# Splitting the scan's result in one piece instead of four, and a matrix product issued in two steps instead of one

## The diff under test

Two things change. In `mm2_group` the 24 matmuls of one group are recorded as two steps: the 16 that read `xh`, and the 8 that read `xl`. Both write the same accumulator. And the split of the scan's result, before in four pieces of 512 columns (three recorded ahead of the output store and of the last two scans, the fourth after them), becomes one piece of 2048 columns, recorded after the last two scans.

```diff
         def mm2_group(c, i, n):
...
-            combos = [(xh, wch, xhk, "wch"), (xh, wcl, xhk, "wcl"),
-                      (xl, wch, xlk, "wch")]
             nmm = 3 * NDT
-            items = []
             idx = 0
-            for (ht, wt, hk_, wk_) in combos:
-                for k in range(NDT):
...
-                    idx += 1
-            P.step_multi("tensor", items)
+            for combos in ([(xh, wch, xhk, "wch"), (xh, wcl, xhk, "wcl")],
+                           [(xl, wch, xlk, "wch")]):
+                items = []
+                for (ht, wt, hk_, wk_) in combos:
+                    for k in range(NDT):
...
+                        idx += 1
+                P.step_multi("tensor", items)
...
-        def h_split_g(c, g):
+        def h_split(c):
             p = c & 1
             vhk = f"vh{p}"
             xhk, xlk = f"xh{p}", f"xl{p}"
-            sl = slice(g * 512, (g + 1) * 512)
-            P.step("scalar", lambda e, pp=p, s=sl: e.copy(xh[pp][:, s], vh[pp][:, s]),
+            P.step("scalar", lambda e, pp=p: e.copy(xh[pp][:], vh[pp][:]),
                    reads=[vhk], writes=[xhk])
-            P.step("gpsimd", lambda e, pp=p, s=sl: e.tensor_tensor(
-                xl[pp][:, s], vh[pp][:, s], xh[pp][:, s], OP.subtract),
+            P.step("gpsimd", lambda e, pp=p: e.tensor_tensor(
+                xl[pp][:], vh[pp][:], xh[pp][:], OP.subtract),
                 reads=[vhk, xhk], writes=[xlk])
...
-            if k < NCH:
-                h_split_g(k, 0)
-                h_split_g(k, 1)
-                h_split_g(k, 2)
             if 2 <= k:
                 y_store(k - 2)
             if k < NCH:
                 scan_j(k, 6)
                 scan_j(k, 7)
-                h_split_g(k, 3)
+                h_split(k)
```

More of the change, by code:

```diff
@@ L384, in mm2_group @@
             bk = (i * 2 + n) % 2
-            xhk, xlk, Ak, Bk = f"xh{p}", f"xl{p}", f"A{p}", f"B{p}"
-            stk = f"stats{p}"
-            sc = sc_of(p)
-            combos = [(xh, wch, xhk, "wch"), (xh, wcl, xhk, "wcl"),
-                      (xl, wch, xlk, "wch")]
+            xhk, xlk = f"xh{p}", f"xl{p}"
             nmm = 3 * NDT
-            items = []
             idx = 0
-            for (ht, wt, hk_, wk_) in combos:
-                for k in range(NDT):
[L395 to L402, removed]
-                    idx += 1
-            P.step_multi("tensor", items)
+            for combos in ([(xh, wch, xhk, "wch"), (xh, wcl, xhk, "wcl")],
[3 more added lines that the diff above has]
+                    for k in range(NDT):
+                        items.append((lambda e, ii=i, nn=n, kk=k, b=bk, hh=ht,
+                                      ww=wt, pp=p, st=(idx == 0),
+                                      sp=(idx == nmm - 1): e.matmul(
+                            psm2[b][:, 0:512],
+                            hh[pp][:, kk * CT + ii * 128: kk * CT + (ii + 1) * 128],
+                            ww[:, kk * D + nn * 512: kk * D + (nn + 1) * 512],
+                            start=st, stop=sp),
+                            [hk_, wk_], [f"psm2{bk}"]))
+                        idx += 1
+                P.step_multi("tensor", items)
         def mm2_evac(c, i, n):
```

## The program it belongs to

```python
lam = sigmoid(log_lambda_raw)
values = (1 - lam) * (x @ Wb.T + bb)          # product mm1
h[t] = lam * h[t-1] + values[t]               # the scan over the rows
out = h @ Wc.T + bc                           # product mm2
z = layernorm(out + x) * gamma + beta
x1 = layernorm(x + z)
# the second layer: rows of x1 and columns of rhs are rounded to int8 steps
acc = q_x1 @ q_rhs                            # product mm3
y = layernorm(x1 + acc * x1_scale * rhs_scale)
```

## Baseline

| | |
|---|---|
| Time, median of 2 runs | 2845.43 us (2837.21 to 2853.64) |
| The profiled execution's own time | 2811.3 us |
| Its span in the profile (slowest core, core 3) | 2809.5 us |
| Busy: PE (TensorE matmul) | 1841.6 us, 66% |
| Busy: ACT (ScalarE) | 1091.7 us, 39% |
| Busy: DVE (VectorE) | 884.6 us, 31% |
| Busy: POOL (GpSimd) | 619.8 us, 22% |
| Chain that ended last, shares by engine | PE 40%, ACT 24%, DVE 13%, issue 13%, POOL 7%, DMA 2% |
| PE waited at line 373 for ACT's line 378 | 232.3 us in 38 waits |

### One profiled run, no edit

The page is one execution under the profiler, slowest core; times in us unless marked ns, Lnnn a source line. Parts: engine busy times, 40 slices in busy tenths (PEclk is TensorE's granted clock), DMA queues, the critical chain, the costliest instruction groups (busy, mean ns, idle before and its releaser), DMA issues.

```text
span 2809.5 us, 32977 instructions; the slowest of 8 cores (2779.6 to 2809.5 us)
## 1 busy us (share of the span) xinstructions
PE 1841.6 (66%) x11392; PEld 1170.2 (42%) x11392; DVE 884.6 (31%) x1898; ACT 1091.7 (39%) x1829; POOL 619.8 (22%) x360
## 2 busy tenths in 40 slices
PE   0358776667776666677766666677766666677741
PEld 0135444444543444444543444444533444444420
DVE  1212233333233333333233333333333333333322
ACT  2122344434333444434333444443343444443333
POOL 0001222212222222112222222122222222122220
PEclk9997777888888888788878887888888888888875
DMA  5210000000000000000000000000000000000000
GB/s 142 75 23 8 8 31 31 31 22 25 23 31 23 31 30 31 31 16 28 25 24 30 31 31 31 28 19 23 31 23 31 31 31 31 23 24 23 23 15 30
DMA packets 23892, 83.91 MB, mean 30 GB/s; under 512 B 3760, under 2 KB 3760, under 8 KB 23728
## 3 DMA queue, kind: packets, MB, share of 16 engines
q1 hardware_dynamic: 14848, 47.72, 5.8%
q0 software_dynamic: 8880, 34.08, 3.0%
HBM read 48.24 MB, written 33.56 MB: 29 GB/s over the span
## 4 chain that ended last, share of the span: by engine, by line
PE 40%; ACT 24%; DVE 13%; issue 13%; POOL 7%; DMA 2%; DVEq 1%; ACTq 1%; POOLq 0%; SPq 0%
PE psm L397 25%; PE psm L438 8%; POOL big L570 4%; ACT big L541 4%; DVE big L556 4%; ACT big L619 3%; DVE stats L623 3%; ACT big L632 3%; POOL Ab L455 3%; ACT big L596 3%; ACT big L568 2%; PE pstq L373 2%; PE pstx L354 2%; ACT stats L475 2%; DVE big L600 1%
## 5 line engine op out<-in xcount | busy, mean ns | idle before, releaser
L397 PE MATMUL psm<-wch,big 128*128 128x512 bf16 x2048 | 507.8, 393 | 0.0
L527 PE MATMUL psm<-big,wbh 128*128 128x256 bf16 x4096 | 484.9, 277 | 2.1 <-DVE big L362 2.1
L570 POOL TENSOR_TENSOR big<-big 128x512 bf16<-128x512 f32 x128 | 147.7, 1154 | 1298.8 <-ACT big L568 1296.5
L527 PEld LDWEIGHTS psm<-big,wbh 128*128 128x128 bf16 x4096 | 406.3, 99 | 61.4 <-issue 3.4
L354 PE MATMUL pstx<-idf,big 128*128 128x128 f32 x512 | 135.5, 420 | 373.4 <-DMA big<-x 359.3
L373 PE MATMUL pstq<-idb,big 128*128 128x128 bf16 x512 | 73.2, 295 | 423.1 <-ACT big L378 232.3
L447 ACT ACTIVATE Ab<-psm,zcol,stats 128x512 f32<-128x512 f32 x128 | 99.1, 774 | 606.7 <-PE psm L438 602.3
L397 PEld LDWEIGHTS psm<-wch,big 128*128 128x128 bf16 x2048 | 206.2, 101 | 251.3 <-issue 46.6
L455 POOL TENSOR_TENSOR Ab<-Ab,csbc 128x1024 f32<-128x1024 f32 x64 | 150.3, 2349 | 687.3 <-ACT Ab L447 687.3
L556 DVE TENSOR_TENSOR_SCAN big<-lamc,big 128x256 f32<-128x256 f32 x256 | 191.7, 749 | 290.0 <-POOL big L570 171.5
L354 PEld LDWEIGHTS pstx<-idf,big 128*128 128x128 f32 x512 | 94.6, 222 | 382.8 <-issue 382.6
(11 more groups left out here) (72 smaller groups left out, 1826.0 us busy)
## 6 DMA issues: line engine op xcount, KB each, us to landing
big<-x SPq DMA_DIRECT2D x64, 512.0 KB, 3.6
y<-big POOLq DMA_DIRECT2D x32, 1024.0 KB, 4.4
big<-wbT SPq DMA_DIRECT2D x1, 4096.0 KB, 23.5
big<-wcT SPq DMA_DIRECT2D x1, 4096.0 KB, 16.5
big<-rhs SPq DMA_DIRECT2D x1, 4096.0 KB, 16.3
gbc<-gamma SPq DMA_DIRECT2D x1, 512.0 KB, 6.6
bbc<-beta SPq DMA_DIRECT2D x1, 512.0 KB, 8.3
ccbc<-bc SPq DMA_DIRECT2D x1, 512.0 KB, 11.7
```

The costliest lines, as they stand in the source:

```text
L397: e.matmul(psm2[b][:, 0:512], hh[pp][:, kk * CT + ii * 128: kk * CT + (ii + 1) * 128], ww[:, kk * D + nn * 512: kk * D + (nn + 1) * 512], ...
L527: st=(idx == 0), sp=(idx == nmm - 1): e.matmul(psm1[b][:, oo * CT:(oo + 1) * CT], w[:, kk * D + jj * 128: kk * D + (jj + 1) * 128], xx[pp] ...
L570: P.step("gpsimd", lambda e, pp=p, s=sl: e.tensor_tensor(xl[pp][:, s], vh[pp][:, s], xh[pp][:, s], OP.subtract), reads=[vhk, xhk], writes= ...
```

## Forecast, written ahead of the run

The prediction took the round as bound by a chain of waits through ScalarE, GpSimd and VectorE. Its terms, (3.3 - 1.2) x 32 = 67 us saved, led to a forecast of 2775 us, with a range of 2730 to 2812 us.

## Measured

The edit saved 3.3% of the run time.

The changed kernel takes 2702.83 us, the median of 11 runs. Against the kernel before, timed beside it, the ratio is 0.9674, with a 95% interval of 0.9627 to 0.972: 3.3% faster. The ratio, and not the difference of the two medians, tells what the change does, since both runs behind 2845.43 us are slow ones that it leaves out, 1.7% and 2.3% above the fastest run of that kernel (2788.94 us). The profiled execution has a span of 2700.5 us, against 2809.5 before.

The account below looks back on a forecast made before the run.

Parts of the forecast that it names:

- the first term of the sum: End of each round: the one-piece split puts the first evacuation of the next chunk's transposes 3.3 us earlier, all on the path.
- The copy of 2048 columns: ScalarE's copy in the one-piece split, behind the last two scans: at most 2.5 us, estimated at 2.3 us.
- The cost of the two steps: In mm2 on TensorE, the second step waits for the first to drain: some 0.3 us per group, 1.2 us per round.
- That the two steps bring nothing: At mm2's start, about 1429.5, `xl` is ready, since GpSimd ends at about 1429.0; splitting mm2 gains nothing.
- GpSimd's remainder: GpSimd's part of the split, after the wide copy: leaves the path and takes 4.6 us, to about 1429.0.
- The output store: Goes out earlier, beside the load of `x`, which has slack; no size given.
- The other side: The drain between mm2's two steps costs 0.8 us instead of 0.3; 3.2 us a round cancel the gain: 2842 us.

## Review

### Why the prediction was right in its mechanism, and too small

The forecast was 2775 us from 2845.43, a saving of 2.5% (its sum, 67 us less, gives 2778). Measured were 3.3% (ratio 0.9674, interval 0.9627 to 0.972). Applied to 2845.43 us the ratio gives 2753 us, inside the range of 2730 to 2812. The 2702.83 us themselves lie below that range, because the kernel before was faster too when timed beside the changed one (2788.94 us at best). Per round of the main loop, of which there are 32, the forecast was 3.3 - 1.2 = 2.1 us less, and the traces show 79.37 - 76.65 = 2.72 us.

**The main cause.** Before, the split of the scan's result in four pieces was held up by waits that the data did not need: each copy on ScalarE waited until GpSimd had read the piece before, because one name covered the whole buffer, and the last two scans waited for GpSimd too. With one piece these waits are gone. From the end of ScalarE's last norm step to the first evacuation of the next chunk's transposes it took 4.34 us instead of 8.50. That 4.16 us stood on the path in every round. With that split alone (mm2, the second matrix product, left in one step) the kernel took 2658.12 us, 0.9531 of the time before. With the four pieces kept in their old order, and only names of their own for each piece, it took 0.9517, and 3.95 of its 4.24 us per round were saved in the same stretch: the waits were the cause, not the four instructions. With only the order changed it became slower, 1.0109.

**The step that was mis-sized** is the first term of the sum, what the single split brings forward: 3.3 us per round by the prediction and 4.16 us measured. It was read from a single round. There the stretch before was 8.78 us, while the mean is 8.50: VectorE's rounding began 0.46 us after the norm step, and 0.11 us after it in each of the 31 other rounds of that trace. That late start was carried into the forecast for the new order. The copy of 2048 columns was put at 2.3 us and took 1.90, less than four times a copy of 512 columns (4 x 0.62 us). And the durations were laid end to end with small gaps, where the profile shows an instruction starting 0.08 to 0.09 us before the end of its forerunner on the same engine. Together (0.35, 0.40 and some 0.3 us) they are why the first evacuation was forecast 5.4 us after the norm step and came 4.33 us after it.

**The cost of the two steps** of mm2 was put at 0.3 us for each of four groups, taken from transposes in the setup that wait for one another (0.41 us apart) and transposes of one step (0.10 us apart). It is 0.31 us: the third block of eight matmuls starts 2.04 us after the second instead of 1.73. That the two agree so closely is partly luck: the transposes in the setup ran at a granted clock of 1.00 and those of one step at 0.50. Where the latter ran at 1.00 in the same trace they are 0.055 us apart, and the estimate would have been 0.36 us. With the two steps alone the kernel took 1.0203 of the time before. The stretch of mm2 and mm3 grew by 1.51 us there (by 1.42 us in the changed kernel), of which 4 x 0.31 = 1.24 us are the drains (the waits of the second step for the end of the first). The rest, 0.27 us (0.19 in the changed kernel), lies at the first block of mm2, where the mean granted clock was 0.74 (0.78) instead of 0.83; the forecast has no term for it, and why the clock was lower there is not shown. So both terms were too small, the saving by 0.86 us and the cost by 0.2, and the second error took back part of the first.

**That the two steps bring nothing** was right. The step of 16 matmuls was to start ahead of GpSimd's remainder (the subtraction that gives the low half of the split). But where mm2 was left in one step GpSimd was done at 1423.40 and mm2 started at 1423.81 in the round looked at, and in the whole program mm2 waited for GpSimd once, for 0.3 us, so there was nothing to run ahead of. The remainder took 4.06 us for 2048 columns instead of the 4.6 forecast, which helped: the margin is 0.4 us.

**The output store** now goes out beside the load of `x`, as forecast, and both land later (the load in 4.1 us instead of 3.6, the store in 6.9 instead of 4.4, medians). In the round shown it costs nothing, since the first transposes that need that load end at 1354.05 and are not evacuated before 1360.9.

**The other side** of the forecast, that a drain costs 0.8 us and cancels the gain, did not come: 0.31 us.

### What to carry to other kernels

When two engines take turns over pieces of one buffer, look at whether they wait for the data or for a name: a copy that waits for another engine's reading of a different piece is a false wait. Either give each piece a name of its own or do the whole buffer at once; cutting a copy in pieces under one name made two engines take turns here and was worse than not cutting it (8.50 us against 4.34). Before a group of matmuls is cut in two to let it start early, check in the trace that its late operand is late at all, since each cut cost 0.31 us of TensorE here. And a forecast in microseconds is only as good as the time that it starts from, which was 2% too long here: forecast the saving as a share.

### What the runs showed of the hardware

Two scans of VectorE, 128x256 each, take 1.60 us together, but 3.14 us when GpSimd subtracts two SBUF operands meanwhile. The shortest, median and longest scan (ns) of the kernel in which each of the four pieces got a name of its own, and behind it those of the kernel before:

```profile
L559 DVE TENSOR_TENSOR_SCAN big<-lamc,big x256: 691/751/1650, 206.4 to 2551.9; 128x256 f32<-128x256 f32 x128
```

```profile
L556 DVE TENSOR_TENSOR_SCAN big<-lamc,big x256: 690/751/753, 208.4 to 2695.3; 128x256 f32<-128x256 f32 x128
```

No scan took over 753 ns where the false waits kept the two engines apart. So the false waits of the kernel before also hid this cost, and the wide split avoids it, since its subtraction starts after the scans (no scan over 753 ns in the changed kernel either). The Trainium skill, "SBUF — State Buffer", section "Who interferes with whom", says that a VectorE instruction with two SBUF inputs contends with a GpSimd instruction that reads SBUF. The scan has two SBUF inputs (`lamc` and the values), and the trace agrees, with 1650 ns against 751. That the overlap is the cause is read from the timeline: of the 256 scans of that kernel 66 overlap a subtraction on GpSimd, and 63 of these took 1387 ns or more (the other three overlap it for at most 0.52 us), while none of the 190 without overlap took over 753. No run took the subtraction away.
